# Cross-attention row maxima from half-array products: pairs side by side, two-bank ring slots

### What is the reference?

```python
def _L0_xattn_ref(q, k, v, attention_mask, Wq, bq, Wk, bk, Wv, bv, Wo, bo):
    HEAD_DIM = D_MODEL // N_HEADS          # 512 // 16 = 32
    qm = _split_heads(q @ Wq.T + bq)
    km = _split_heads(k @ Wk.T + bk)
    vm = _split_heads(v @ Wv.T + bv)
    scores = jnp.einsum('bnlh,bnph->bnlp', qm, km) / np.sqrt(HEAD_DIM)
    scores = jnp.where(attention_mask[:, None, None, :], scores, MASK_FILL)
    attn = jax.nn.softmax(scores, axis=-1)
    out = jnp.einsum('bnlp,bnph->bnlh', attn, vm)
    return out.transpose(0, 2, 1, 3).reshape(B, L, D_MODEL) @ Wo.T + bo
```

### What was edited?

The product for the maxima uses the leading parts and the mask bias alone: 33 rows of contraction in place of 97. Two such products run for one ring entry, one on array rows 0 to 32 and one on rows 64 to 96, for two neighbouring 512-column tiles of keys; they fill a slot of two banks, and one maximum over 1024 columns reads it. The ring has two such slots, and the score tiles have two banks in place of three. To make this possible the stacked rows of q and k are laid out anew, the low part of k (and its partner in q) in two halves, so that the score product has 114 rows; q has a second buffer, `qm`. In a step the two pairs stand between the first and the second score tile, the sums on TensorE come right behind the values, and the fourth score tile comes after both. Every head but the last has six steps' sums on TensorE, where three heads of four had five.

```diff
-    TILES = KC * QB
-    PER = TILES // STEPS
+    PAIRS = KC // 2 * QB
+    PER = PAIRS // STEPS
-    ROWS_K = 3 * XD + 2
+    HALF = XD // 2
+    BIAS, LOW, HIGH, SHIFT = XD, XD + 1, 2 * XD, 3 * XD
+    GAP = LOW + HALF
+    ROWS_K = SHIFT + 2 + HALF
-    SCORES, SBANKS, O, DEN, R, BANKS = 0, 3, 3, 4, 5, 3
+    SCORES, SBANKS, O, DEN, R, PAIR_SLOTS = 0, 2, 2, 3, 4, 2
-    on_pe = [[4, 6, 8, 10, 12, 14] if n % 4 == 3 else [4, 6, 8, 11, 13] for n in range(XH - 1)] + [[5, 10, STEPS - 1]]
+    on_pe = [[4, 6, 8, 10, 12, 14] for n in range(XH - 1)] + [[5, 10, STEPS - 1]]
...
-        return min(PER * i + AHEAD, (TILES + 2) * max(i - START, 0) // (TURN_STEP + 1 - START))
+        return min(PER * i + AHEAD, (PAIRS + 2) * max(i - START, 0) // (TURN_STEP + 1 - START))
...
-        def ring(entry):
-            return g["ps"][:, R + entry % BANKS, :]
+        def ring(entry, half=0):
+            return g["ps"][:, R + entry % PAIR_SLOTS * 2 + half, :]
...
-                for part, row in ((0, 0), (1, XD), (0, 2 * XD)):
+                for part, row, first, rows in ((0, 0, 0, XD), (1, LOW, 0, HALF), (0, HIGH, 0, XD), (1, SHIFT + 2, HALF, HALF)):
...
-                if entry >= BANKS:
-                    pe.wait_ge(s["ring_out"], entry + 1 - BANKS)
+                if entry >= PAIR_SLOTS:
+                    pe.wait_ge(s["ring_out"], entry + 1 - PAIR_SLOTS)
                 if kind == "max":
-                    last = nc.tensor.matmul(out, m["q"][0:3 * XD + 1, n % QS, qb * P:(qb + 1) * P],
-                                            m["k"][0:3 * XD + 1, n % 2, kc * BANK:(kc + 1) * BANK], start=True, stop=True)
+                    at = slice(qb * P, (qb + 1) * P)
+                    nc.tensor.matmul(out, m["q"][0:BIAS + 1, n % QS, at], m["k"][0:BIAS + 1, n % 2, kc * BANK:(kc + 1) * BANK],
+                                     start=True, stop=True)
+                    last = nc.tensor.matmul(ring(entry, 1), m["qm"][HIGH:SHIFT + 1, n % QS, at],
+                                            m["k"][HIGH:SHIFT + 1, n % 2, (kc + 1) * BANK:(kc + 2) * BANK], start=True, stop=True)
...
-                    for i in range(4):
-                        scores(n, 4 * step + i)
-                        for event in todo[i:(i + 1 if i < 3 else None)]:
-                            through_ring(event)
-                        if i == 2 and step > 0:
-                            values(n, step - 1)
-                        elif i == 2 and n > 0:
-                            values(n - 1, STEPS - 1)
+                    scores(n, 4 * step)
+                    for event in todo[:2]:
+                        through_ring(event)
+                    scores(n, 4 * step + 1)
+                    scores(n, 4 * step + 2)
+                    if step > 0:
+                        values(n, step - 1)
+                    elif n > 0:
+                        values(n - 1, STEPS - 1)
                     if step - 1 in on_pe[n]:
                         own_sums(n, step - 1)
                     if step == SUM_STEP and n > 0:
                         other_sums(n - 1)
+                    scores(n, 4 * step + 3)
+                    for event in todo[2:]:
+                        through_ring(event)
...
-                    nc.vector.tensor_reduce(m["mx"][:, idx % QB, idx // QB:idx // QB + 1], ring(entry), AX_X, ALU.max
+                    both = g["ps"][:, R + entry % PAIR_SLOTS * 2:R + entry % PAIR_SLOTS * 2 + 2, :].rearrange("p a c -> p (a c)")
+                    nc.vector.tensor_reduce(m["mx"][:, idx % QB, idx // QB:idx // QB + 1], both, AX_X, ALU.max
                                             ).then_inc(s["ring_out"], 1)
```

More of the change, by code:

```diff
@@ L356, in found @@
     def found(i):
-        return min(PER * i + AHEAD, (TILES + 2) * max(i - START, 0) // (TURN_STEP + 1 - START))
+        return min(PER * i + AHEAD, (PAIRS + 2) * max(i - START, 0) // (TURN_STEP + 1 - START))
     def events(n, step):
         todo = []
-        for tile in range(found(n * STEPS + step), found(n * STEPS + step + 1)):
-            head = 1 + tile // TILES
+        for pair in range(found(n * STEPS + step), found(n * STEPS + step + 1)):
+            head = 1 + pair // PAIRS
             if head < XH:
-                todo.append(("max", head, tile % TILES))
+                todo.append(("max", head, pair % PAIRS))
         if step == TURN_STEP and n + 1 < XH:
@@ L372, in events @@
         return todo
-    before = [("max", 0, i) for i in range(TILES)] + [("turn", 0, 0)]
+    before = [("max", 0, i) for i in range(PAIRS)] + [("turn", 0, 0)]
     def beside(j, t):
@@ L387, in cross_attention @@
     with ExitStack() as ctx:
-        s = semaphores_again(nc, ctx, "xa", "early ones rows scored p sum_pool sum_dve pv pe_sum den den_read ring_in ring_out topped maxed row out_read inv "
+        s = semaphores_again(nc, ctx, "xa", "early ones gap gapped rows scored p sum_pool sum_dve pv pe_sum den den_read ring_in ring_out topped maxed row out_read inv "
                              "in0 in1 hi lo vprod vout vs0 vs1 q0 q1 q2 v00 v01 v10 v11 " + " ".join(f"k{par}{q}" for par in range(2) for q in range(QUARTERS)))
@@ L398, in summed @@
             return s["sum_pool"], DONE_POOL[n] + on_pool[n].index(t) + 1
-        m = buffers(nc, ctx, "xa", k=([P, 2, CTX], F32R), v=([P, 2, CTX // P, XD], F32), q=([P, QS, S], F32R),
+        m = buffers(nc, ctx, "xa", k=([P, 2, CTX], F32R), v=([P, 2, CTX // P, XD], F32), q=([P, QS, S], F32R), qm=([P, QS, S], F32R),
                     p=([P, RING, 2 * BANK], F32), sums=([P, 2, 2 * BANK], F32), zeros=([P, 2 * BANK], F32), ones=([P, XD], F32),
-                    mx=([P, QB, KC], F32), top=([P, QB], F32), row=([P, QB, 2], F32), o=([P, S], F32), d=([P, S], F32),
+                    mx=([P, QB, KC // 2], F32), top=([P, QB], F32), row=([P, QB, 2], F32), o=([P, S], F32), d=([P, S], F32),
                     den=([P, 2, QB], F32))
@@ L417, in load_k @@
                 cols = slice(q * CTX // QUARTERS, (q + 1) * CTX // QUARTERS)
-                for part, row in ((0, 0), (1, XD), (0, 2 * XD)):
-                    sp.dma_start(words(m["k"][row:row + XD, n % 2, cols].rearrange("r (t c) -> r t c", c=BANK)),
-                                 k_view[part, q, n]).then_inc(k_in[n % 2][q], 16)
+                for part, row, first, rows in ((0, 0, 0, XD), (1, LOW, 0, HALF), (0, HIGH, 0, XD), (1, SHIFT + 2, HALF, HALF)):
+                    sp.dma_start(words(m["k"][row:row + rows, n % 2, cols].rearrange("r (t c) -> r t c", c=BANK)),
+                                 k_view[part, q, n][first:first + rows]).then_inc(k_in[n % 2][q], 16)
             def load_q(n):
-                for part, row in ((0, 0), (0, XD), (1, 2 * XD)):
-                    sp.dma_start(words(m["q"][row:row + XD, n % QS, :]),
-                                 scr["q"][part, n * XD:(n + 1) * XD]).then_inc(q_in[n % QS], 16)
+                for dst, part, row, first, rows in ((m["q"], 0, 0, 0, XD), (m["q"], 0, LOW, 0, HALF), (m["q"], 1, HIGH, 0, XD),
+                                                    (m["q"], 0, SHIFT + 2, HALF, HALF), (m["qm"], 0, HIGH, 0, XD)):
+                    sp.dma_start(words(dst[row:row + rows, n % QS, :]),
+                                 scr["q"][part, n * XD + first:n * XD + first + rows]).then_inc(q_in[n % QS], 16)
             def load_v(n, half):
@@ L432, in load_rows, with fill_gap @@
             def load_rows(par):
-                sp.dma_start(words(m["k"][3 * XD:3 * XD + 1, par]), scr["maskbias"]).then_inc(s["rows"], 16)
-                sp.dma_start(words(m["k"][3 * XD + 1:ROWS_K, par]), scr["ones"]).then_inc(s["rows"], 16)
+                sp.dma_start(words(m["k"][BIAS:BIAS + 1, par]), scr["maskbias"]).then_inc(s["rows"], 16)
+                sp.dma_start(words(m["k"][SHIFT:SHIFT + 1, par]), scr["maskbias"]).then_inc(s["rows"], 16)
+                sp.dma_start(words(m["k"][SHIFT + 1:SHIFT + 2, par]), scr["ones"]).then_inc(s["rows"], 16)
+            def fill_gap():
+                for q in range(QUARTERS):
+                    cols = slice(q * CTX // QUARTERS, (q + 1) * CTX // QUARTERS)
+                    sp.dma_start(words(m["k"][GAP:HIGH, 0, cols].rearrange("r (t c) -> r t c", c=BANK)),
+                                 k_view[0, q, 0][0:HIGH - GAP]).then_inc(s["gap"], 16)
+            sp.wait_ge(s["ones"], 1)
             load_q(0)
@@ L440, in _ @@
             load_q(1)
+            fill_gap()
             for j in range(VT):
@@ L481, in through_ring @@
                 if kind == "max":
-                    kc, qb = idx // QB, idx % QB
+                    kc, qb = idx // QB * 2, idx % QB
                     if idx == 0:
-                        pe.wait_ge(q_in[n % QS], n // QS * 48 + 48)
+                        pe.wait_ge(q_in[n % QS], n // QS * 80 + 80)
                         if n < 2:
-                            pe.wait_ge(s["rows"], 32 * n + 32)
+                            pe.wait_ge(s["rows"], 48 * n + 48)
```

(31 more changed lines are left out.)

### What did one profiled run look like?

The page is one execution under the profiler, slowest core; times in us unless marked ns, Lnnn a source line. Parts: engine busy times, 40 slices in busy tenths (PEclk is TensorE's granted clock), DMA queues, the critical chain, the costliest instruction groups (busy, mean ns, idle before and its releaser), DMA issues. The chain is left out here.

```text
span 2012.1 us, 25022 instructions; the slowest of 8 cores (1997.0 to 2012.1 us)
## 1 busy us (share of the span) xinstructions
PE 1844.2 (92%) x9266; PEld 1162.2 (58%) x9266; DVE 1275.5 (63%) x1834; ACT 975.7 (48%) x1565; POOL 887.3 (44%) x409
## 2 busy tenths in 40 slices
PE   4999799999999999999999999999797987389999
PEld 2877588864444444444444444443584656268887
DVE  3566534427777766677767677755636763767776
ACT  2333333334556555555556556556323541066665
POOL 0000000017788789887889888887004640000000
PEclk8999899999999999999999999999898997589999
DMA  5699875545333223333323333300344312349995
GB/s 173 211 265 292 280 215 181 171 133 129 73 72 87 59 63 84 77 73 88 72 49 88 72 72 88 91 9 1 126 168 126 107 67 71 118 133 337 334 331 193
DMA packets 156433, 270.67 MB, mean 135 GB/s; under 512 B 11796, under 2 KB 88212, under 8 KB 142996
## 3 DMA queue, kind: packets, MB, share of 16 engines
q1 hardware_dynamic: 156312, 269.07, 45.9%
HBM read 207.88 MB, written 61.15 MB: 134 GB/s over the span
## 5 line engine op out<-in xcount | busy, mean ns | idle before, releaser
L666 DVE TENSOR_REDUCE xa_mx<-ps 128x1 f32<-128x512 f32 x1024 | 648.4, 684 | 330.6 <-PE ps L497 328.9
L657 POOL TENSOR_TENSOR xa_sums<-xa_p,xa_sums 128x1024 f32<-128x1024 f32 x321 | 770.1, 2399 | 150.9 <-ACT xa_p L636 114.5
L636 ACT ACTIVATE xa_p<-ps 128x512 f32<-128x512 f32 x1024 | 546.4, 602 | 403.2 <-PE ps L516 400.3
L516 PE MATMUL ps<-xa_q,xa_k 98*128 98x512 f32 x1024 | 440.6, 437 | 4.0 <-ACT xa_p L636 3.4
L497 PE MATMUL ps<-xa_k,xa_q 97*128 97x512 f32 x1024 | 403.8, 399 | 5.2 <-DMA xa_k<-scr_k 4.8
L516 PEld LDWEIGHTS ps<-xa_q,xa_k 98*128 98x128 f32 x1024 | 193.0, 190 | 337.1 <-ACT xa_p L636 264.5
L530 PE MATMUL ps<-xa_p,xa_v 128*32 128x512 f32 x2048 | 275.8, 611 | 9.8 <-ACT xa_o L600 9.1
L657 POOL TENSOR_TENSOR xa_sums<-xa_p,xa_zeros 128x1024 f32<-128x1024 f32 x16 | 38.1, 2382 | 445.1 <-ACT xa_p L636 445.1
L497 PEld LDWEIGHTS ps<-xa_k,xa_q 97*128 97x128 f32 x1024 | 194.7, 190 | 43.5 <-DVE xa_mx L666 8.2
L1460 DVE TENSOR_TENSOR ex_w_lo<-m_parts,ex_w_hi 128x2048 fp32r<-128x2048 f32 x64 | 145.9, 2282 | 2.2 <-ACT ex_w_hi L1433 2.2
L562 PE MATMUL ps<-w_wv_hi,xa_k 128*128 128x512 f32 x512 | 129.5, 395 | 14.8 <-DVE xa_k L686 14.8
(11 more groups left out here) (203 smaller groups left out, 2242.9 us busy)
## 6 DMA issues: line engine op xcount, KB each, us to landing
m_parts<-in_w_gate_up SPq DMA_DIRECT2D x64, 1024.0 KB, 6.5
xa_k<-scr_k SPq DMA_DIRECT2D x192, 256.0 KB, 4.4
c_raw<-in_ctx SPq DMA_DIRECT2D x32, 1024.0 KB, 9.7
scr_v<-xa_p SPq DMA_DIRECT2D x16, 1024.0 KB, 5.7
xa_v<-scr_v SPq DMA_DIRECT2D x32, 512.0 KB, 6.3
scr_k<-proj_khi SPq DMA_DIRECT2D x15, 1024.0 KB, 11.6
scr_k<-proj_klo SPq DMA_DIRECT2D x15, 1024.0 KB, 15.5
m_parts<-in_w_down SPq DMA_DIRECT2D x64, 128.0 KB, 7.3
```

Of the source, the lines that this page charges most:

```text
L516: nc.tensor.matmul(g["ps"][:, SCORES + count % SBANKS, :], m["k"][0:ROWS_K, n % 2, tile * P:(tile + 1) * P], m["q"][0:ROWS_K, n % QS, :], ...
L636: nc.scalar.activation(m["p"][:, group % RING, tile % 2 * BANK:(tile % 2 + 1) * BANK], g["ps"][:, SCORES + count % SBANKS, :], ACT.Exp, sc ...
L657: nc.gpsimd.tensor_tensor(mine, m["p"][:, group % RING, :], mine if i else m["zeros"][:], ALU.add).then_inc(s["sum_pool"], 1)
L666: nc.vector.tensor_reduce(m["mx"][:, idx % QB, idx // QB:idx // QB + 1], ring(entry), AX_X, ALU.max).then_inc(s["ring_out"], 1)
```

### How fast was the old version?

| | |
|---|---|
| median of three runs | 2015.78 us |
| profiled execution: own time, span of its slowest core | 2013.65 us, 2012.1 us |
| busy in the span: TensorE, VectorE, ScalarE, GpSimd | 92%, 63%, 48%, 44% |
| 900 to 1100 us: TensorE, VectorE, ScalarE, GpSimd busy, of 200 us | 198.01, 142.19, 116.25, 169.65 |
| granted clock in that stretch | 1.00 |
| score matmuls (L516), first and last start | 443.1 us, 1403.1 us |
| maximum of one bank (L666), mean | 684 ns |

### Faster or slower?

Change in run time: +2.7%.

The changed kernel takes 2072.18 us (median of ten runs) against 2017.58 us of the kernel before, measured beside it: 1.0268 times as long, 95% interval 1.0254 to 1.0282. The profiled execution took 2073.0 us, its slowest core 2071.2 us.

What follows compares the result with a forecast made beforehand. TensorE was taken to bound the heads, with the two score banks as new limit. 2015.8 us plus 27 (+13 fourteen heads, +11 last head, +3 forming) gave about 2043; the forecast was 2040 us, range 2000 to 2085.

Steps and rivals of the forecast that it cites:

- The halved products are paid back in switches: In a step, two side-by-side pairs need 0.79 us of TensorE in place of 0.93, with 0.33 us for tiling switches.
- Two score banks set the step: The third score tile waits for the exponential of the first, making a step 3.09 us, +0.06 x 16 a head.
- The sums of the weights behind the values, 1.1 us gained a head: Sums behind the values save one switch; with six steps instead of 5.25, a head gains 1.1 us.
- Fourteen heads, +13 us: Two-bank loop, sums and waits on two ring slots together add 0.9 us a head, +13 us over 14 heads.
- the waits put down for the output and the turn on two slots: In each of the fourteen heads, waits of turn and output on two ring slots cost about +1 us.
- The last head, +11 us: The last head, without maxima, goes from 2.58 us a step to 3.09 + 0.16 in the same loop, +11 us.
- The forming of the values, +3 us: Beside the values' forming, 32 single pairs of 0.56 us replace 64 products of 0.23 us, +3 us.
- Head 0, no change: The prediction's sum has no separate term for head 0.

### Why was the prediction right in direction and under half the size?

**The main cause.** The change made the kernel 2.7% slower because it gained nothing in the steady heads and lost about 48 us around them, as medians of the cores: 18.4 us while the values are formed, 13.2 in head 0, 7.5 in the last head, 4.8 before the forming and 3.9 after the attention. The forecast was 2040 us and slower; 2072 us came out, an increase of 55 us in place of 24. The step that failed most is the forming of the values, put at +3 us, and next to it head 0, put at nothing without a reason.

**The halved products are paid back in switches: right, a little short in size.** The prediction gave two pairs 0.79 us on TensorE in place of 0.93. With exponentials of half the length, which take the wait for ScalarE out, a step is 2.98 us, and without its four score tiles and its values 2.98 - 4 x 0.23 - 1.19 = 0.87 us are left for the two pairs and their switches. With the same pairs formed on the whole array, at twice the streaming, a steady head took 59.9 us against 59.7: the halves are worth 0.2 us of 60. In the forming, where the pairs stand one by one, 32 of them took 4.6 us longer as halves than on the whole array, though each streams 0.23 us less: a switch and its way back costs 4.6 / 32 + 0.23 = 0.37 us there and 0.87 - 2 x 0.23 = 0.41 us in a step, where 0.33 was put down. The Trainium skill, "TensorEngine Tiling (Array Packing)", section "Key Properties", has both sides of this: tiles work in parallel, and a change of the tiling mode drains the engine. This case's trace agrees with the first (both products of a pair at 902.02 us, 0.50 us each), and the 0.37 to 0.41 us is what such a change and its way back took here.

**Two score banks set the step: right.** The loop, in which a step's third score tile waits for the exponential of its first, was to make a step 3.09 us; it is 3.10 us. Halving the exponentials took 1.8 us off each head and brought the last head from 53.3 to 47.2 us. In the old order of work two banks alone cost 4.1 us a head; in the changed order, in which the pairs stand where the wait would be, all but 0.12 us a step is hidden.

**The sums of the weights behind the values, 1.1 us gained a head: right.** A step with sums on TensorE was 1.20 us longer than one without in the kernel before (4.27 against 3.07 us) and is 0.86 us longer in the changed one (3.96 against 3.10), as medians on the slowest core from 700 to 1300 us: 6 x 0.86 in place of 5.25 x 1.20 us is 1.1 us less a head.

**Fourteen heads, +13 us: mis-sized.** They came out at -0.6 us. A step before was 3.07 us from values to values, not the summed 3.03, and the waits put down for the output and the turn on two slots (+1 us a head) did not show at that size.

**The last head, +11 us: mis-sized.** It was +7.5 us. The rate before, 31 exponentials in 20 us, was taken from one stretch; the whole head took 45.8 us, 2.86 us a step and not 2.58. With the kernel before on two score banks, nothing else changed, the last head took 53.6 us.

**The forming of the values, +3 us: the step that failed most.** It was +18.4 us. The switches were priced (about 4.5 us measured), but nothing was asked of the transfers in front. The change loads keys in sixteen pieces where there were twelve, q in more pieces and its second buffer `qm` besides, and fills the unused rows between the stacked parts of k, all ahead of the third context tile, and it lets the queue begin only behind VectorE's memsets. On core 0 that load is issued 13.7 us later, 6.9 us of it by the later beginning and 6.9 by the longer list. With the third tile loaded ahead of the memsets and of the list the forming took 205.6 us, with the other transfers spread as well 199.8 us.

**Head 0, no change: wrong by omission.** It grew by 13.2 us, with 34.1 us at the lower granted clock in place of 13.7. About half of the growth, 7.0 us, belongs to the halved pairs: with whole-array products in their place head 0 took 78.4 us, and the clock stayed full from the fifth step on. With products that nobody reads added at its start, so that its first three steps ran at the full clock, it still took 87.6 us. So the halved pairs, in steps where TensorE also waits for VectorE's maxima on the two slots, are what the clock followed. Which property of them it is, fewer rows, half the streaming or the switches, no run separates. The other 6.2 us stayed with whole-array products. They lie in the first four steps, which took 16.4 us before and 22.3 there (sums of the medians by step); two score banks alone, in the old order of work, made them 17.5 us, and what cost the rest no run shows.

**The start and the end.** The memsets ahead of the first low part (the split of the first context tile on VectorE) delay the forming. On core 0 of the changed kernel that split begins at 241.50 us, right behind the last memset and 6.4 us after ScalarE began its part; in the kernel before it begins 1.9 us after. The first product of the forming came at 248.2 to 252.2 us in the four kernels with the memsets in front (medians of cores), at 245.8 and 247.5 in the two that put them behind, and at 243.4 and 244.9 in the two of the old layout, so that part of the delay stays unexplained. The 3.9 us after the attention, in instructions that did not change, were 3.8 to 7.0 us in every run of the new layout and 0.0 with two banks in the old one; their cause was not tried and stays open.

**How far the direction was luck.** Of the 27 us forecast, 24 were put on heads 1 to 15, which lost 6.9 us. Some 40 us were lost where the sum had 3. The limits named for the heads were the right ones, but most of the slowdown came from places that the forecast did not look at.

### What carries over to other kernels?

Halving the streaming of a product by tiling the array buys only what is left after the switches to and fro (0.87 us in place of 0.93 here), so group the products of one tiling, and first ask which wait takes over: here one PSUM bank less for the scores tied TensorE to ScalarE's exponentials. A change of layout is also a change of transfers: look at what stands in the queue behind the added loads and what the queue itself waits for, at the first place where an engine waits for a load. And look at the granted clock where an engine shares its time with waits: in head 0 the halved products went with 34.1 us at the lower level, whole-array products in their place with 17.1, and the kernel with the halves was 7.0 us slower there.

### What was not expected of the hardware?

With 33-row pairs TensorE ran about 22 us of the last twelve steps of head 0 at the lower granted clock, on the mean of the cores; with 96-row products in the same places and on the same two ring slots, none. Busy shares do not tell the two apart: 19.08 of 20 us at a mean clock of 0.67 against 17.50 at 1.00, in the stretch from 500 to 520 us on the slowest cores.
